# Transposes of the normalised attention move from step 0 to step 3 of a batch, the projection a batch later

### What is the reference?

```python
h = _adaln(x, t_vec, Wss1, bss1)
qkv = _linear(h, Wqkv, bqkv).reshape(B, L, 3, nh, hd)
q, k, v = (qkv[:, :, i].transpose(0, 2, 1, 3) for i in range(3))
scores = jnp.einsum('bhqd,bhkd->bhqk', q, k) / jnp.sqrt(hd) + attn_mask + attn_bias
scores = jnp.where(key_padding_mask[:, None, None, :], big_neg, scores)
w = jax.nn.softmax(scores, axis=-1)
attn_out = jnp.einsum('bhqk,bhkd->bhqd', w, v).transpose(0, 2, 1, 3).reshape(B, L, H)
x = x + _linear(attn_out, Wproj, bproj)
h2 = _adaln(x, t_vec, Wss2, bss2)
m = _linear(_gelu_exact(_linear(h2, Wmlp1, bmlp1)), Wmlp2, bmlp2)
return x + m
```

### What was edited?

On TensorE the transposes of the normalised attention of batch b - 2 go from step 0 to step 3, behind the token transposes of batch b + 2. The projection, which follows them, goes from batch b - 2 in step 2 to batch b - 3 in step 1, and v of batch b + 1 from step 1 to step 2. ScalarE's rounding and evacuation and VectorE's split and residual move with them, and the waits that guard job_x are adjusted. The last projection but two now falls into the tail, whose order changes too: the last `attend` stands before the projection of batch B - 2, no longer behind it.

```diff
--- before.py
+++ after.py
@@ -602,21 +602,21 @@
                         round_k(b + 1, job_y)
                     if s == 1 and prev:
                         evacuate_attn(b - 1, 0)
-                    if s == 1 and prev2:
-                        round_attn(b - 2)
-                    if s == 2 and nxt:
+                    if s == 3 and nxt:
                         evacuate_v(b + 1, job_y, 1 - odd)
                     if s == 4 and nxt2:
                         scale_high(b + 2)
                     if s == 4 and chunk is not None:
                         modulate(B + chunk, chunk, 1)
+                    if s == 4 and prev2:
+                        round_attn(b - 2)
                     if s == 5 and prev:
                         evacuate_attn(b - 1, 1)
                         install_v(b, odd)
                     if s == 6 and nxt2:
                         round_q(b + 2)
-                    if chunk is not None and (chunk, s) in ((0, 6), (1, 0), (1, 2), (1, 6)):
-                        save_up({(0, 6): 0, (1, 0): 1, (1, 2): 2, (1, 6): 3}[chunk, s])
+                    if chunk is not None and (chunk, s) in ((0, 6), (1, 0), (1, 3), (1, 6)):
+                        save_up({(0, 6): 0, (1, 0): 1, (1, 3): 2, (1, 6): 3}[chunk, s])
                     for half in range(2):
                         if s >= 3:
                             exp_unit(b, s - 3, half)
@@ -647,10 +647,11 @@
             for half in range(2):
                 exp_unit(B - 1, 5, half)
             evacuate_attn(B - 1, 0)
+            for half in range(2):
+                exp_unit(B - 1, 6, half)
             round_attn(B - 2)
-            for p in (6, 7):
-                for half in range(2):
-                    exp_unit(B - 1, p, half)
+            for half in range(2):
+                exp_unit(B - 1, 7, half)
             gelu_part(0, 0)
             gelu_part(0, 1)
             evacuate_attn(B - 1, 1)
@@ -888,7 +889,7 @@
                 round_h(c)
                 split_modulated(c)
 
-            def batch(b, prev=True, prev2=True, nxt=True, nxt2=True, nxt3=True, chunk=None, chunk_next=None):
+            def batch(b, prev=True, prev2=True, prev3=True, nxt=True, nxt2=True, nxt3=True, chunk=None, chunk_next=None):
                 for s in range(PAIRS):
                     bias_and_max(b, 2 * s)
                     if s == 6 and nxt2:
@@ -904,8 +905,8 @@
                     if s == 0 and chunk_next is not None:
                         dve.wait_ge(x1_ready, chunk_next + 1)
                         ln_stats_of(B + chunk_next, chunk_next)
-                    if s == 1 and prev2:
-                        split_attn(b - 2)
+                    if s == 2 and prev3:
+                        first_residual(b - 3)
                     if s == 2 and nxt3:
                         ln_aggregate(b + 3)
                     if s == 2 and chunk_next is not None:
@@ -923,25 +924,27 @@
                     if s == 5 and not prev:
                         add_qkv_bias(1, 4, 6, v_bias_products)
                     if s == 5 and prev2:
-                        first_residual(b - 2)
+                        split_attn(b - 2)
                     if s == 7 and prev:
                         normalize(b - 1, 0)
                         normalize(b - 1, 1)
 
-            batch(0, prev=False, prev2=False)
-            batch(1, prev2=False)
-            with dve.Fori(2, B - 3) as b:
+            batch(0, prev=False, prev2=False, prev3=False)
+            batch(1, prev2=False, prev3=False)
+            batch(2, prev3=False)
+            with dve.Fori(3, B - 3) as b:
                 batch(b)
             batch(B - 3, nxt3=False, chunk_next=0)
             batch(B - 2, nxt2=False, nxt3=False, chunk=0, chunk_next=1)
             batch(B - 1, nxt=False, nxt2=False, nxt3=False, chunk=1)
 
 
+            first_residual(B - 3)
             ln_moments_of(B + 2, 2)
+            ln_normalize(B + 2, 2)
             split_attn(B - 2)
+            split_gelu(0, 0, gelu_hi, gelu_lo)
             first_residual(B - 2)
-            ln_normalize(B + 2, 2)
-            split_gelu(0, 0, gelu_hi, gelu_lo)
             split_gelu(0, 1, gelu_hi, gelu_lo)
             normalize(B - 1, 0)
             normalize(B - 1, 1)
@@ -1080,29 +1083,36 @@
                                              tile_position=(0, 32 * k))
                 last.then_inc(attended, 1)
 
-            def transpose_o(b):
+            def transpose_o(b, last=False):
 
                 pe.wait_ge(attn_evacuated, 2 * b + 2)
-                wait(pe, x1_ready, b)
+                if last:
+                    pe.wait_ge(x1_ready, b)
+                else:
+                    wait(pe, n_split, b)
                 pe.nop(nofuse=True)
                 for qt in range(TT):
                     for g in range(GROUPS):
                         for half in range(2):
                             rows = slice(64 * half, 64 * half + 64)
-                            last = pe.transpose((attn_ps, job_x)[half][:, qt, 64 * g:64 * g + 64],
+                            done = pe.transpose((attn_ps, job_x)[half][:, qt, 64 * g:64 * g + 64],
                                                 attn_t[rows, g, qt * P:(qt + 1) * P], ident[rows, rows])
-                last.then_inc(o_transposed, 2)
+                done.then_inc(o_transposed, 2)
 
             def transpose_attn(b):
                 pe.wait_ge(normalized, 2 * b + 2)
+                wait(pe, x1_ready, b)
+                pe.nop(nofuse=True)
                 for t in range(TT):
                     for c in range(CT):
                         src = attn[:, t].rearrange("p h d -> p (h d)")[:, c * P:(c + 1) * P]
                         last = pe.transpose(job_x[:, c, t * P:(t + 1) * P], src, ident[:])
                 last.then_inc(n_transposed, 1)
 
-            def project(b):
+            def project(b, behind_o=True):
                 pe.wait_ge(n_split, b + 1)
+                if behind_o:
+                    pe.wait_ge(normalized, 2 * (b + 1) + 2)
                 for t in range(TT):
                     rows = slice(t * P, (t + 1) * P)
                     last = products(job_x[:, t], [(attnT_hi[:, c, rows], attnT_lo[:, c, rows], wproj_hi[:, c],
@@ -1191,7 +1201,7 @@
                 wait(pe, gelu_ready, 8 * (c - 1) + 2 * j + 2)
                 up_part(j, up_ps[j])
 
-            def batch(b, prev=True, prev2=True, nxt=True, nxt2=True, chunk=None):
+            def batch(b, prev=True, prev2=True, prev3=True, nxt=True, nxt2=True, chunk=None):
                 for s in range(PAIRS):
                     scores(b, s)
                     if s >= 3:
@@ -1200,14 +1210,12 @@
                         transpose_scores(b - 1, s + 5)
                     if s == 0 and prev:
                         attend(b - 1, 0)
-                    if s == 0 and prev2:
-                        transpose_attn(b - 2)
                     if s in (0, 2, 6) and not prev:
                         idle_products(10)
-                    if s == 1 and nxt:
+                    if s == 1 and prev3:
+                        project(b - 3)
+                    if s == 2 and nxt:
                         v_tiles(b + 1, job_y)
-                    if s == 2 and prev2:
-                        project(b - 2)
                     if s == 4 and not prev:
                         pe.wait_ge(mod_ready, 4)
                         bias_products(4, 6, v_bias_products)
@@ -1220,8 +1228,10 @@
                     if s == 3 and chunk == 1:
                         pe.wait_ge(up_saved, 3)
                         transpose_x(B + 1)
-                    if chunk is not None and (chunk, s) in ((0, 5), (0, 7), (1, 1), (1, 5)):
-                        first_up_part({(0, 5): 0, (0, 7): 1, (1, 1): 2, (1, 5): 3}[chunk, s])
+                    if s == 3 and prev2:
+                        transpose_attn(b - 2)
+                    if chunk is not None and (chunk, s) in ((0, 5), (0, 7), (1, 2), (1, 5)):
+                        first_up_part({(0, 5): 0, (0, 7): 1, (1, 2): 2, (1, 5): 3}[chunk, s])
                     if s == 7 and chunk == 1:
                         pe.wait_ge(up_saved, 4)
                         pe.wait_ge(h_split, B + 2)
@@ -1237,12 +1247,13 @@
 
             pe.wait_ge(k_split, 4)
             idle_products(16)
-            batch(0, prev=False, prev2=False)
+            batch(0, prev=False, prev2=False, prev3=False)
             pe.wait_ge(mod_ready, 4)
             pe.wait_ge(qkv_bias_ready, 2)
             pe.wait_ge(w_split, 10)
-            batch(1, prev2=False)
-            with pe.Fori(2, B - 2) as b:
+            batch(1, prev2=False, prev3=False)
+            batch(2, prev3=False)
+            with pe.Fori(3, B - 2) as b:
                 batch(b)
             batch(B - 2, nxt2=False, chunk=0)
             batch(B - 1, nxt=False, nxt2=False, chunk=1)
@@ -1250,15 +1261,16 @@
 
             transpose_scores(B - 1, 5)
             attend(B - 1, 0)
```

(9 more changed lines are left out.)

### What does the profiler show before the change?

How to read it: one execution, slowest core, us unless ns; L and a number is a source line. 1 busy time by engine, 2 the same in 40 slices (tenths; PEclk the granted TensorE clock), 3 DMA queues, 4 the chain that set the end, 5 groups by cost and what they waited for, 6 DMA issues and landing times.

```text
span 548.9 us, 19437 instructions
## 1 busy us (share of the span) xinstructions
PE 526.1 (96%) x6454; PEld 464.8 (85%) x6454; DVE 421.7 (77%) x1632; ACT 316.1 (58%) x666; POOL 340.5 (62%) x348
## 2 busy tenths in 40 slices
PE   3999999999999999999999999989999999999998
PEld 3988778778778778778788778779999999999997
DVE  3578889889899899898989997747656676656653
ACT  5446767767767767777877767692432223432240
POOL 4759998988988988989999988741121111121100
DMA  8574565465364355376474452000000100000101
GB/s 316 164 208 109 158 177 137 115 182 145 103 179 147 102 180 155 93 208 160 109 176 136 99 156 60 3 2 20 19 19 19 38 19 19 19 19 19 38 20 39
DMA packets 38893, 56.05 MB, mean 102 GB/s; under 512 B 4743, under 2 KB 31693, under 8 KB 38861
## 3 DMA queue, kind: packets, MB, share of 16 engines
q1 hardware_dynamic: 37360, 53.53, 34.2%
q10 hardware_dynamic: 1500, 2.13, 1.4%
HBM read 34.63 MB, written 20.99 MB: 101 GB/s over the span
## 4 chain that ended last, share of the span: by engine, by line
PE 90%; DVE 3%; issue 3%; ACT 1%; DMA 1%; ACTq 0%; DVEq 0%
PE trans_ps L1062 11%; PE scores_ps L1046 10%; PE attn_ps L1078 10%; PE job_y L993 6%; PE attn_ps L993 5%; PE attn_ps L994 5%; PE attn_ps L995 5%; PE job_y L994 4%; PE job_y L995 4%; PE scores_ps L993 4%; PE scores_ps L995 4%; PE scores_ps L994 4%; PE job_y L1002 3%; PE job_x L993 2%; DVE shifted L813 2%
## 5 line engine op out<-in xcount | busy, mean ns | idle before, releaser
L361 POOL TENSOR_TENSOR shifted<-shifted,row_max 128x512 f32<-128x512 f32 x256 | 260.5, 1044 | 37.0 <-DVE row_max L813 36.5
L813 DVE CUSTOM_DVE_ANT_0 shifted<-scores_ps,bias 128x256 f32<-128x256 f32 x512 | 186.3, 420 | 37.4 <-PE scores_ps L1046 33.9
L1062 PE MATMUL trans_ps<-ident,shifted 64*128 64x64 f32 x2048 | 86.7, 224 | 4.0 <-issue 2.2
L1062 PEld LDWEIGHTS trans_ps<-ident,shifted 64*128 64x128 f32 x2048 | 78.6, 139 | 9.8 <-issue 9.4
L356 POOL TENSOR_TENSOR ln_rs<-ln_ve,minus_half 128x2 f32<-128x2 f32 x32 | 22.4, 701 | 102.9 <-DVE ln_ve L700 102.8
L515 ACT ACTIVATE probs_t<-trans_ps 128x512 f32<-128x512 f32 x128 | 69.4, 597 | 27.2 <-PE trans_ps L1062 26.0
L515 ACT ACTIVATE more_probs<-trans_ps 128x512 f32<-128x512 f32 x128 | 69.6, 599 | 22.2 <-PE trans_ps L1062 22.0
L467 ACT ACTIVATE hT<-job_y,mod 128x256 f32<-128x256 f32 x32 | 16.3, 562 | 103.6 <-PE job_y L1002 103.5
L993 PE MATMUL attn_ps<-w_hi,gelu_hi 128*128 128x256 f32 x240 | 68.3, 284 | 0.0
L1046 PE MATMUL scores_ps<-stack 49*128 49x256 f32 x512 | 64.5, 327 | 3.6 <-DVE row_max L813 2.6
L994 PE MATMUL attn_ps<-w_lo,gelu_hi 128*128 128x256 f32 x240 | 67.0, 279 | 0.0
(11 more groups left out here) (181 smaller groups left out, 1276.1 us busy)
## 6 DMA issues: line engine op xcount, KB each, us to landing
stack<-qk_parts SPq DMA_DIRECT2D x186, 128.0 KB
qk_parts<-qk SPq DMA_DIRECT2D x30, 512.0 KB, 4.2
tokens<-in_x_dram SPq DMA_DIRECT2D x16, 256.0 KB, 3.1
out_dram<-result SPq DMA_DIRECT2D x15, 256.0 KB, 2.1
probs_t<-in_L_cond_Wmlp_dram SPq DMA_DIRECT2D x1, 1024.0 KB, 7.8
stack<-pad_scores SPq DMA_DIRECT2D x64, 4.0 KB
result<-in_L_cond_Wmlp_dram SPq DMA_DIRECT2D x4, 256.0 KB, 4.1
shifted<-in_L_cond_Wqkv_dram SPq DMA_DIRECT2D x1, 768.0 KB, 6.8
```

Of the source, the lines that this page charges most:

```text
L361: pool.tensor_tensor(s, s, row_max[:, u, :].unsqueeze(2).to_broadcast([P, 2, S]), ALU.subtract).then_inc(shift_done, 1)
L813: dve.tensor_tensor_reduce(out=shifted[:, u % 8, qt], in0=scores_ps[SCORE_BANKS[u]][:, qt], in1=bias[:, qt], scale=1.0, scalar=-FLT_MAX, o ...
L1062: last = pe.transpose(trans_ps[half][:, k, (2 * kt + qt) * 64:(2 * kt + qt + 1) * 64], shifted[rows, 2 * (p % 4) + k, qt, kt * P:(kt + 1) ...
```

### What were the times without the change?

| what | value |
|---|---|
| device time, median of 3 runs | 553.59 us (551.33 to 554.5) |
| the profiled execution: its time, its span | 550.69 us, 548.9 us |
| TensorE busy | 526.1 us, 96% of the span |
| VectorE busy | 421.7 us, 77% |
| GpSimd busy | 340.5 us, 62% |
| ScalarE busy | 316.1 us, 58% |
| granted TensorE clock, mean | 1.00 |
| one attention batch (199.75 to 220.09 us) | 20.35 us |
| a stretch of attention, 208 to 236 us: busy | TensorE 27.48, VectorE 25.54, GpSimd 25.16, ScalarE 20.71 us of 28.00 |

### What did the forecast say?

TensorE was taken to bound the attention stage, busy about 27.3 of every 28 us, so only shortening its own order counts. Sum: 553.6 - 5.9 (batches) + 0.7 (tail) = 548.4 us; predicted 548.5 us, range 545.5 to 552.5.

### What happened to the run time?

The edit hardly moved the run time (-0.39%).

The changed kernel takes 551.23 us (median of 20 runs, 548.88 to 553.03) against 552.75 us of the kernel before in the same comparison (20 runs). The ratio is 0.9961 with a 95% interval of 0.9948 to 0.9974: 0.39% or 2.2 us faster (1.5 us by the two medians alone), clear of noise, inside the forecast range, and less than half of the 5.2 us that the forecast's sum gives. The profiled execution took 549.92 us, its span is 547.9 us (550.69 and 548.9 before).

A forecast was written before the change was run, and what follows sets the result against it.

The forecast's parts named there:

- a wait in step 3 has room for the transposes: Step 3, token transposes to next score transposes: 1.39 us holding 0.94 us of work; with 0.59 us added, about 1.5 us.
- a batch gains 0.45 us: Steady batch: the 0.59 us leaving step 0 is saved whole, less 0.14 us in step 3; 5.9 us over 13 batches.
- v in step 2 leaves its evacuation enough time: Step 2: with v moved there, its evacuation has just enough time before the token transposes.
- the rounding in step 4 lies beside the long attend: Step 4: ScalarE's moved rounding of 0.84 us lies beside the long attend there.
- The strongest way to slower: Step 4's rounding delays exponentials; transposes of steps 5 to 7 wait some 0.5 us more than saved; 560 us; slower 0.07.
- The tail, counted as 0.7 us lost: Tail: gives back 0.7 us, some 1.5 us of waiting of which about 0.8 us only replaces a later wait.
- 1.5 us ahead of the last attend: Tail: the last attend, right behind its score transposes, waits some 1.5 us for a rounding rest and a 1.08 us exponential pair.
- ScalarE's later wait of 0.8: Tail: about 0.8 us of the wait at the last attend only replaces the later wait on ScalarE.

### Why was the prediction right in direction and range, and wrong in size?

The changed kernel is 0.39% or 2.2 us faster (interval of the ratio 0.9948 to 0.9974). The forecast was 5.2 us faster, with 0.76 for more than 0.5% and 0.17 for what came, a change within 0.5%. The forecast time of 548.5 us was counted from 553.6 us, a median of three runs; twenty runs gave 552.75 us, so 0.8 us of the distance to the measured 551.23 us is not the change's. The main cause of the gain is the one forecast: TensorE's four attention transposes left step 0, where their 0.59 us were paid in full, for step 3, where TensorE waited for ScalarE's exponentials to free a bank. The main cause of its being small is that 3.8 of the 6.8 us gained in the batches are given back at the two ends: 1.36 us in batch 0 and 2.47 us in and just behind the tail, of which 1.6 us are a whole projection moved there. The forecast had 0.7 us for all of this.

- The step that a wait in step 3 has room for the transposes, and that a batch gains 0.45 us, was right, and slightly too low. A steady batch went from 20.35 to 19.80 us. From the token transposes to the next score transposes it took 1.39 us before and 1.42 after with twice the transposes, 0.03 us more where 0.14 were forecast: eight in a row take 1.02 us, shorter than twice the 0.59 us of four. With the four token transposes issued twice in the kernel before, a batch kept its 20.35 us and the kernel its time (ratio 0.9996, 0.9977 to 1.0015); with the attention transposes issued twice in step 0 a batch took 20.80 us and the kernel 1.15% more. Over batches 2 to 15 the gain was 6.8 us where 5.9 were forecast. The forecast multiplied by 13 batches; 14 have these transposes, which at 0.45 us each would have made 6.3 us.
- The step that v in step 2 leaves its evacuation enough time, and that the rounding in step 4 lies beside the long attend, was right for the steady batch. No new wait of TensorE stands at either; the rounding ran from 220.58 to 221.44 while the attend ran from 220.74 on. The strongest way to slower, ScalarE's exponentials late in steps 5 to 7, did not come about.
- The first batch was not in the sum: a term taken as nothing without a reason. In batch 0 TensorE's step 1 had v, which hid a wait for VectorE, and step 2 had ten filler products of 1.45 us. With v moved, step 1 idles 1.52 us and step 2 holds the fillers and v: it went from 1.82 to 3.22 us. With v put back in step 1 in batch 0 alone, step 2 took 1.82 us again, steps 2 to 4 took 6.17 instead of 7.52 us, and the kernel ran in 549.65 us, 0.9937 of the kernel before. The prediction read the steady batch and took the moved jobs to stand alone in their new steps everywhere.
- The tail, counted as 0.7 us lost, is the mis-sized term: it measured 2.16 us up to the first MLP token transposes and 0.31 us just behind them. The forecast counted only waits: 1.5 us ahead of the last attend, which measured 1.34, less ScalarE's later wait of 0.8, which did go. It left out the projection that a later batch number moves into the tail, 1.60 us of TensorE. With that projection cut from twelve matmuls to two, the tail was shorter by 1.17 us, the whole of what was cut, and the wait of 1.34 us stayed. In return batch 2 has no projection, but it gained only 0.77 us, 0.2 us more than its neighbours: its next scores waited 0.91 us for VectorE's row maxima, and those of step 4 another 0.44 us.
- The rest of the tail, 0.56 and 0.31 us, is near the 0.7 us forecast, but it does not come from the waits that the forecast named. The last exponential pair ended 1.60 us later than before, as the projection alone would make it; the 0.56 us arise behind it, where the last transposes back stood still for 0.98 us until VectorE's residual of batch 14 was done, which the new order puts behind the split of a GELU part. With the projections and the attends in another order, close to that before, the tail took 21.47 us instead of 21.44: it then ended on ScalarE's 8.25 us from the last exponential to the GELU that frees the bank, the same time as in the kernel before, but a wait of 1.02 us stood ahead of the moved projection. In that order the residual came before the split, and the wait of 0.98 us was gone. Two orders cost the same; whether a third is shorter was not run, nor the residual moved alone.
- A smaller part went to VectorE: batches 10 to 13 gained 0.35 us each where batches 3 to 9 gained 0.56. Half of that was there before (20.27 against 20.37 us a batch); the other half is a 128x2 addition that, behind the moved residual on VectorE, ran into GpSimd's subtractions and held up the row maxima on which the next scores wait. With layer norm put ahead of the residual those four batches were together 0.49 us shorter.

That gives, by the two profiles, 6.8 us in the batches from 2 on and 0.2 in batch 1, less 1.5 in batch 0 (1.36 and some clock) and 2.5 in the tail and just behind: 3.0 us, where the timed runs give 2.2 (1.4 to 2.9 by the interval). The profile of the kernel before reached its first scores 2.0 us earlier than that of the changed one, because its granted clock did not fall there. These 2.0 us are left out of the 3.0. The difference between 3.0 and 2.2 us is not settled; single profiles differ by more than that at the start.

### What carries over to other kernels?

When work is moved along a software pipeline, price the steady round and then walk through the first and the last rounds: a job moved one round later leaves the first round, where its absence may save little (0.2 us here), and enters the tail, where its whole time counts. Ask in each place what the busy engine would be doing otherwise: four more transposes cost nothing in step 3, where TensorE would wait for an exponential pair, and their full time in step 0, behind an attend, and issuing them twice in the old kernel showed either in one run. A wait taken away by another order of the tail came back under another name, so a tail is judged by its whole length.

### What did the runs show of the hardware?

A tiny VectorE operation can take as long as the GpSimd operation it meets. The 128x2 addition took 0.17 us where GpSimd was idle, 0.66 to 1.00 us in batches 3 to 14 of the changed kernel, and 1.95 us in batch 2; in each of these thirteen batches it ended within 0.05 us of the end of one or several GpSimd subtractions in a row, of about 1.04 us each. The Trainium skill says in SBUF — State Buffer, section "Who interferes with whom", that a `tensor_scalar` in a two-port mode and a GpSimd instruction exclude each other, and that the one that comes second is blocked for the whole instruction. The trace agrees that the addition ends only with a subtraction that ran before it; which mode it ran in no run shows. In batch 2 the operation, started at 78.46, sat through the rest of one subtraction and a whole second one, until 80.41.

The granted clock fell, in stretches of 4 us between 26 and 38 us, to a mean of 0.57 to 0.70 in seven of eight profiled executions. In the changed kernel it was 1.00 from 26 to 30 us, with TensorE busy 3.61 of the 4 us, and 0.57 in the next 4. In two of the eight it fell a second time between 42 and 50 us: with v put back in batch 0 one step of that batch took 4.03 us instead of 2.55. Four profiled kernels have the same code up to the end of batch 0 (the changed one, its two other tails, and that with layer norm ahead of the residual) and reached it at 51.5 to 53.5 us: 2 us that no change of the code has made.
